# Two scatters with addition under way, ordered by a table that the chip computes

### What is the reference?

```python
def _routing(logits):
    top2_vals, top2_idx = jax.lax.top_k(logits, TOP_K)      # 2 of 8 experts for each row
    ...
    return (multiplier, top2_idx)

x = hidden_states.reshape(-1, H)                            # 4096 x 256
logits = jnp.einsum('th,eh->te', x, gate_w)
multiplier, top2_idx = _routing(logits)
out = jnp.zeros_like(x)
for e in range(NUM_EXPERTS):
    w_e = jnp.sum(multiplier * (top2_idx == e), axis=-1)
    h = jax.nn.silu(x @ w1[e].T) * (x @ w3[e].T)            # 256 -> 512
    out = out + w_e[:, None] * (h @ w2[e].T)                # 512 -> 256

x = x + _L0_attn_ref(xn, ...) + _L0_ffn_ref(xn, ...)
```

### Which lines change?

Scatters with addition get two semaphores in turn. Scatter i waits for scatter i - 2 in every case (its own semaphore), and then for a value on the other semaphore that it loads from the table `add_need` into a register: 16 times the number of scatters that must have landed there. That number includes scatter i - 1 where tile i belongs to a later expert than tile i - 1 or where tile i is an empty one; elsewhere it includes only scatters that have landed anyway. The table takes four more VectorE operations in `route_experts` and one more iota at the start. Scatters 1 and 2 always wait for the one ahead.

```diff
             def add_slots(i):
 
                 pool.wait_ge(*e_y.at(i + 1))
-                if i:
-                    pool.wait_ge(*e_add.at(i))
+                if i >= 2:
+                    pool.wait_ge(*e_add[i % 2].at(i // 2))
                     pool.sem_inc(e_added.sem, 1)
+                if i in (1, 2):
+                    pool.wait_ge(*e_add[(i - 1) % 2].at(1))
+                if i >= 3:
+                    so_far = pool.value_load(add_need[0:1, i:i + 1], min_val=16, max_val=16 * (NT // 2 + 2))
+                    pool.wait_ge(e_add[(i - 1) % 2].sem, so_far)
+                    alone(pool)
                 pool.indirect_dma_start(out=out, out_offset=rows_of(slot_to, i), in_=yb[i % YR][:], in_offset=None,
-                                        compute_op=ALU.add).then_inc(*e_add.one)
+                                        compute_op=ALU.add).then_inc(*e_add[i % 2].one)
...
-            pool.wait_ge(*e_add.at(NT))
+            for k in range(2):
+                pool.wait_ge(*e_add[k].at((NT + 1 - k) // 2))
...
                 done(dve.tensor_scalar(tile_need[:], tile_exp[:], 1.0, None, ALU.add))
+                pairs = by_pair[:, :, :].rearrange("p a b -> p (a b)")
+                done(dve.tensor_tensor(far[:, 1:NT], tile_exp[:, 1:NT], tile_exp[:, 0:NT - 1], ALU.subtract))
+                done(dve.tensor_scalar(far[:, 1:NT], far[:, 1:NT], 1.0, None, ALU.is_ge))
+                done(dve.scalar_tensor_tensor(far[:, 1:NT], tile0[:, 1:NT], pinc[:, E - 1:E], far[:, 1:NT],
+                                              ALU.is_ge, ALU.max))
+                done(dve.scalar_tensor_tensor(add_need[:, 1:NT], far[:, 1:NT], 16.0, pairs[:, 0:NT - 1],
+                                              ALU.mult, ALU.add))
```

More of the change, by code:

```diff
@@ L48 @@
 CHUNKS = ((0, WO), (WCR, WSPLIT))
-N_CONST = 15
+N_CONST = 16
 R_EXP = (11, 20)
@@ L107, in build @@
         tile_off = tensor("tile_off", [P, NT], I32)
+        add_need = tensor("add_need", [P, NT], I32)
+        by_pair = tensor("by_pair", [P, (NT + 3) // 2, 2], F32)
         blank_at = here()
@@ L284, in build @@
         e_y = Signal("e_y")
-        e_add = D("e_add")
+        e_add = [D(f"e_add{k}") for k in range(2)]
         e_added = Signal("e_added", YR)
@@ L434, in _ @@
             for t, pattern, base, by in ((tokid, [[P, NJ]], 1, 1), (spare, [[0, 1]], T + 1, 1),
-                                         (tile0, [[P, NT]], 0, 0), (down, [[-1, E]], E, 0)):
+                                         (tile0, [[P, NT]], 0, 0), (by_pair, [[16, (NT + 3) // 2], [0, 2]], 0, 0), (down, [[-1, E]], E, 0)):
                 pool.iota(t[:], pattern=pattern, base=base, channel_multiplier=by,
```

### Where does the old version spend its time?

One profiled execution on the slowest core, in us unless ns is written; L12 is line 12 of the kernel. 1 busy time (PEld: TensorE's weight loads), 2 busy tenths in 40 slices (PEclk: granted clock), 3 DMA queues, 4 the chain that ended last, 5 costly groups with the idle time before them and its releaser, 6 DMA issues. The chain is left out here.

```text
span 760.1 us, 12560 instructions
## 1 busy us (share of the span) xinstructions
PE 709.8 (93%) x3700; PEld 474.0 (62%) x3701; DVE 430.9 (57%) x757; ACT 387.6 (51%) x617; POOL 304.6 (40%) x292
## 2 busy tenths in 40 slices
PE   2899999999999999999997999999999999999980
PEld 2555667667677776767663666666666666666650
DVE  6899698777878577674942333433343333434330
ACT  3666775857767574754451344444444444444430
POOL 5342000000048786812001355555555555555532
PEclk9899999999999999999999999999999999999996
DMA  9634005041330605142499433333333333333431
GB/s 321 217 99 160 2 31 197 25 194 56 124 125 22 229 2 194 57 170 84 166 376 363 113 58 58 61 56 54 59 58 56 55 55 56 56 55 55 56 40 22
DMA packets 42835, 80.52 MB, mean 106 GB/s; under 512 B 5968, under 2 KB 34896, under 8 KB 41520
## 3 DMA queue, kind: packets, MB, share of 16 engines
q1 hardware_dynamic: 26832, 61.23, 22.0%
q0 software_dynamic: 15680, 18.69, 15.4%
q10 hardware_dynamic: 288, 0.15, 0.1%
HBM read 49.51 MB, written 30.55 MB: 105 GB/s over the span
## 5 line engine op out<-in xcount | busy, mean ns | idle before, releaser
L528 POOL DMA_INDIRECT out<-yb,slot_to x71 | 112.6, 1586 | 142.8 <-issue 94.5
L1680 PE MATMUL ps<-ew,xthi 128*128 x568 | 145.8, 379 | 1.5 <-DVE xtlo L1224 1.3
L1368 DVE SCALAR_TENSOR_TENSOR hh<-ps,gsc,sa 128x512 f32<-128x512 f32 x71 | 53.3, 751 | 153.1 <-ACT sa L844 148.8
L844 ACT ACTIVATE sa<-ps,unx 128x512 f32<-128x512 f32 x71 | 48.8, 688 | 147.4 <-PE ps L1680 147.4
L1540 PE MATMUL ps<-sk,wval 128*128 128x512 f32 x256 | 114.9, 592 | 0.0
L519 POOL DMA_INDIRECT xg<-xn_scratch,slot_from x71 | 70.0, 986 | 79.8 <-PE ps L1452 61.5
L1700 PE MATMUL ps<-ew,hthi 128*128 x568 | 97.2, 273 | 3.0 <-DVE htlo L1375 3.0
L1680 PEld LDWEIGHTS ps<-ew,xthi 128*128 128x128 f16 x568 | 55.5, 98 | 53.0 <-issue 2.2
L491 POOL DMA_INDIRECT slot_scratch<-pay,slot x64 | 78.6, 1228 | 23.7 <-issue 19.5
L1680 PE MATMUL ps<-ew,xtlo 128*128 x284 | 84.5, 379 | 0.0
L1540 PEld LDWEIGHTS ps<-sk,wval 128*128 128x128 f32 x256 | 47.7, 190 | 49.0 <-issue 46.0
(11 more groups left out here) (187 smaller groups left out, 1225.2 us busy)
## 6 DMA issues: line engine op xcount, KB each, us to landing
stage<-wexp_in SPq DMA_DIRECT2D x8, 1536.0 KB, 9.7
ew<-ew_scratch SPq DMA_DIRECT2D x16, 768.0 KB, 10.9
ew_scratch<-ehi SPq DMA_DIRECT2D x8, 768.0 KB, 6.0
ew_scratch<-elo SPq DMA_DIRECT2D x8, 768.0 KB, 7.4
x<-x_in SPq DMA_DIRECT2D x8, 512.0 KB, 6.1
xx<-x_in SPq DMA_DIRECT2D x8, 512.0 KB, 3.9
out<-xx SPq DMA_DIRECT2D x8, 512.0 KB, 3.0
xn_scratch<-xq SPq DMA_DIRECT2D x6, 512.0 KB, 3.1
```

The source lines that it names most:

```text
L528: pool.indirect_dma_start(out=out, out_offset=rows_of(slot_to, i), in_=yb[i % YR][:], in_offset=None, compute_op=ALU.add).then_inc(*e_add.one)
L844: act.activation(sa[u][:], ps[:, 3 - 2 * u, :], ACT.Silu, scale=unx[:, bass.ds(i, 1)]).then_inc(*e_sa.one)
L1368: dve.scalar_tensor_tensor(hh[u][:], ps[:, 4 - 2 * u, :], gsc[:, bass.ds(i, 1)], sa[u][:], ALU.mult, ALU.mult).then_inc(*e_h.one)
L1680: last = pe.matmul(ps[:, bank, :], t[u][:, c * P:(c + 1) * P], ew[:, bass.ds(off + (part + w + c * F), F)], start=(c == 0 and n == 0), sto ...
```

### What were the times without the change?

| what | value |
|---|---|
| time, median of 3 runs (lowest to highest) | 763.0 us (762.4 to 763.17) |
| the profiled execution's own time | 761.93 us |
| its span | 760.1 us |
| TensorE matmul busy | 709.8 us, 93% |
| VectorE, ScalarE, GpSimd busy | 57%, 51%, 40% |
| scatters with addition (L528) | 71, from 425.4 to 751.7 us, mean 1586 ns on GpSimd, of 3.7 to 4.0 us to landing (median 3.8) |
| gathers (L519) | 71, mean 986 ns on GpSimd |
| last eviction of a result (L857) | starts at 742.75 us |

### Faster or slower?

Change in run time: -0.99%.

The changed kernel takes 754.96 us (median of 4 runs, 754.25 to 756.69) against 762.7 us (4 runs, 762.4 to 763.17) for the kernel before: a ratio of 0.9901, with a 95% interval of 0.9883 to 0.9919 (a ratio is worked out from all the runs and is not exactly that of the two medians). The gain of 7.7 us is larger than the 5.4 us forecast, and the time lies 0.3 us under the range. The profiled execution took 754.25 us.

A forecast was written before the change was run, and what follows sets the result against it. TensorE was taken to pace the tile stage and the serial scatter chain's tail to set the end. The sum was 763.0 - 5.7 (earlier last scatter) + 0.3 (added cost) = 757.6 us, range 755.3 to 761.0 us.

The forecast's parts named there:

- the 5.4 us forecast: Whole kernel: 5.7 us from an earlier last scatter, less 0.3 us of cost, taking 763.0 us to 757.6 us.
- the range: Whole kernel: a time of 755.3 to 761.0 us was forecast, around 757.6 us.
- the scatters are a serial chain that trails the results: Tile stage: one scatter every 4.6 us, each idle until the one ahead landed; tile 64's starts 5.8 us after its result.
- the last scatter 5.7 us earlier: End of tile stage: tile 70's scatter starts near 746.0 us instead of 751.70 us; 8.2 us earlier with no conflict.
- the middle of the stage: Mid tile stage: eight result buffers mean the scatters' lag stops nobody, so the change gains nothing there.
- the lag at the end: End of tile stage: last scatter 8.5 us late before; afterwards 2.8 us behind its result, as empty tiles still wait.
- TensorE as busy throughout from 430 us on: Tile stage: TensorE sets the pace, a result about every 4.6 us, and the windows show it busy throughout.
- a scatter 0.3 us behind its result: Tile stage: with two scatters under way the lag goes, and each starts some 0.3 us behind its result.
- the last two to four tiles: End of tile stage: by estimate these are empty, and their scatters still go one by one, 4.56 us apart.
- the 4.56 us a step assumed: End of tile stage: spacing of empty tiles' scatters, putting 68 to 70 near 736.9, 741.4 and 746.0 us.
- the forecast 0.3 us: Mixing stage and register loads: cost added in the sum; four VectorE operations under 1 us together, mostly hidden, loads hidden too.
- The feared case: Tile stage: load drains GpSimd, 1.7 us or more, period exceeds 4.6 us, kernel about 765 us; slower by over 0.2%: 0.05.

### Why was the prediction right on the chain and wrong on what its lag reaches?

The main cause of the gain is that the scatters with addition no longer form a serial chain. Before, each began only when the one ahead had landed, 3.8 us after its start, and needed another 0.8 to 0.9 us to begin: 4.66 us a step, against a result of TensorE every 4.55 us. The chain set the end of the kernel. With the table altered so that every tile waits for the scatter ahead, and all else of the change kept, the kernel took 765.98 us, against 764.44 us for the kernel before on the same chip: the whole gain was gone.

The prediction had this step right: the scatters are a serial chain that trails the results, the end hangs on the last of them, and with the chain broken the lag goes. It forecast the last scatter 5.7 us earlier; it came 7.67 us earlier, at 744.03 us instead of 751.70 us. Two terms were off, in opposite directions: the middle of the stage, taken as nothing, gave 2.97 us, and the lag at the end shrank by 1.0 us less than forecast.

**"With eight result buffers such a lag stops nobody, so in the middle the change gains nothing" was the step that failed.** No row shows a wait for a result buffer, but the buffers aren't the only thing that hangs on a scatter. GpSimd issues in program order, and each gather stands behind a scatter. With scatters 6.5 to 7.8 us behind their results, from tile 53 on, gathers came late too, and TensorE waited: its transposes of gathered rows, mostly 4.55 us apart, stood 5.68 us apart at 678 us and 5.38 us apart at 707 us, and it was busy for 38.38 us of the 40 us from 675 us on, with 246 matmuls in them. In the changed kernel it was busy in all 40, with 265, and the last result came at 740.25 us instead of 743.22 us. Those 2.97 us were taken as zero. The prediction also read TensorE as busy throughout from 430 us on; for these 40 us of the kernel before that was a misreading, and it hid the term.

They are a gain only because the chain is gone as well. In the kernel before with each gather issued ahead of its scatter and all else kept, the last result came 2.1 us earlier and the kernel took 764.7 us against 764.44 us: no change, since the chain still ended at the same time.

**The lag that is left was taken too small, by 1.0 us.** The prediction put a scatter 0.3 us behind its result and the last one 2.8 us behind, as the last two to four tiles, by estimate, are empty and still go one by one. They are five. Measured were 1.51 us in the steady part and 3.78 us at the end, so that the lag at the end fell by 4.70 us and not 5.7 us. The 0.3 us is the gap that GpSimd's timeline shows ahead of a gather, which waits for nothing; the prediction gave no source for it. A scatter that has to be released by another engine took 0.94 us with the register load left out, and the load adds 0.57 us. The steps between the empty tiles were 4.39 to 4.49 us, 0.3 us less in all than the 4.56 us a step assumed. That these tiles hold the end was right: with two blocks of spare rows, so that neighbours share no row and needn't wait, the last scatter was 1.49 us behind its result, and the profiled span 749.9 us instead of 752.4 us (753.16 us, median of 4 runs, on another chip than the changed kernel's 754.96 us).

**The costs were small, as forecast.** The four VectorE operations show as 303.3 us busy instead of 302.4 us up to 400 us. The first result came 0.6 us later than before, but in a stretch (400 to 425 us) where the granted clock was 0.93 and not 1.00, and in the one run of the changed kernel without its register loads it came another 2.2 us later, at 0.86; so the forecast 0.3 us can neither be confirmed nor denied. The feared case, a register load that takes 1.7 us or more and pushes GpSimd's period past TensorE's, didn't occur at 0.57 us.

Sum in the profiled executions: 2.97 us from the earlier last result, 4.70 us from the shorter lag at the end, 7.67 us together; the span shows 7.7 us and the measured times 7.7 us. Of the 2.97 us, 2.83 us arise between tile 55 and tile 64, where gathers were late. The other 0.14 us is what is left of a first result 0.6 us later and of 0.75 us that tiles 5 to 8 took longer in the kernel before; no row names a cause for these.

A scatter lands 3.8 us after the start of its issue, and 2.2 us after its end (3.8 - 1.59). The Trainium skill's page "DMA: Bandwidth & Descriptors", section "Anatomy of one DMA — SWDGE (gpsimd) path", puts a transfer issued by GpSimd at about 2.0 us plus its bytes over 436 GB/s, most of the 2.0 us being the wait for the write's receipt. An estimate from that page for the 128 KB of a scatter is 2.3 us; the trace agrees if one counts from the end of the issue, and has 1.5 us more if one counts from its start. How the 2.2 us divide between moving data and the receipt, no run here shows.

### What carries over to other kernels?

A serial chain of transfers costs its landing time plus the time from landing to the next start, here 3.8 and 0.8 us a step; compare that with the pace of what feeds it, and pair each transfer with its producer: a lag that grows, 1.9 to 8.5 us here, shows a chain that bounds the end though GpSimd, which issues it, is busy for only 40% of the span. A shortfall of 0.10 us a step was enough here, over 70 steps. Then ask what else stands behind the chained instruction in the same engine's program, since buffers in plenty don't protect what is issued in order behind it. And when a wait is relaxed by a table, see whether the cases that still wait, here five empty tiles, sit in the tail; separate targets for them took away another 2.3 us of lag.

### What did the runs show that was not expected?

- The change is described as two scatters under way, but they hardly ever are. In the changed kernel only 2 of 70 steps are shorter than the 3.8 us to landing (3.77 us after tile 21's and 3.25 us after tile 53's scatter); the others are 4.2 us or more. What pays is that the 0.8 us from landing to the next start leaves the path, not that transfers overlap. Nor does a single wait cost much: the first tiles of an expert still wait for the scatter ahead, and their lag is 1.51 to 1.72 us, back at 1.50 to 1.52 us with the next tile.
- GpSimd pauses at the same tile in almost every kernel. The step to tile 53 took 5.95 us before, 5.85 us after, 5.89 us with the wait always made, 5.86 us without loads and 5.85 us with two blocks of spare rows, some 1.3 us more than its neighbours; the step to tile 21 took 5.36 to 5.69 us in these five. With the gathers issued ahead of the scatters tile 53's took 4.68 us, and the long ones were to tiles 14 (5.37 us) and 36 (5.60 us). No row names a cause. GpSimd's timeline of the changed kernel:

```profile
668.39 1.59 POOL L536 DMA_INDIRECT out<-yb,slot_to  x1 [2.97 <-issue]
670.28 0.99 POOL L521 DMA_INDIRECT xg<-xn_scratch,slot_from  x1 [0.30 <-ACT yb L866]
671.64 1.61 POOL L536 DMA_INDIRECT out<-yb,slot_to  x1 [0.38 <-issue]
```

  The serial chain never gets such a pause back (its next step is 4.53 us). Where scatters may follow closely, the next step is 3.25 us and the lag is 1.50 us again at once. That is part of the 0.10 us a step by which the two paces differ. In the kernel before this pause took the lag from 6.31 to 7.71 us at once, and the first wait of TensorE was for the gather issued behind that very scatter. What the pause is was not tried.
- The releaser that the profile names can be wrong where a wait's value sits in a register. The changed kernel's page puts 114.6 us of GpSimd's idle time down to the scatter ahead, though in the steady part a scatter starts 1.51 us behind its own result, tile for tile. With constants in place of the loads, the same idle time is put down to ScalarE's result (99.3 us, 55 times). The Trainium skill's "Perfetto Trace Analysis", section "DMA Instruction — SWDGE (GPSIMD)", has a related trap: the profiled end of such a transfer is the end of making its descriptors. The trace agrees, 1.59 us shown against 3.8 us to landing.
